# Taking ScalarE's sigmoid of i ahead of eight moves in the second chunk of a block

**Profile.** One profiled execution on the slowest core, in us unless ns is written; L12 is line 12 of the kernel. 1 busy time (PEld: TensorE's weight loads), 2 busy tenths in 40 slices (PEclk: granted clock), 3 DMA queues, 4 the chain that ended last, 5 costly groups with the idle time before them and its releaser, 6 DMA issues.

```text
span 546.3 us, 7437 instructions
## 1 busy us (share of the span) xinstructions
PE 521.4 (95%) x2598; PEld 443.0 (81%) x2598; DVE 440.3 (81%) x858; ACT 242.5 (44%) x490; POOL 68.5 (13%) x75
## 2 busy tenths in 40 slices
PE   7997799999999999999979999999999999999997
PEld 7885588998878887888758888799887898778887
DVE  6888999799678995899658998589976899587574
ACT  3653215321973239541665415933189222973020
POOL 3065220003000120001100011000210003000110
PEclk8999899999999999999989999999999999999999
DMA  7730021110401122002400124010140110000202
GB/s 269 259 127 33 7 98 57 40 41 37 154 1 40 59 76 99 1 40 77 154 2 1 38 77 154 1 39 6 72 155 0 40 58 21 1 0 2 77 2 77
DMA packets 15649, 34.00 MB, mean 62 GB/s; under 512 B 1664, under 2 KB 1664, under 8 KB 15488
## 3 DMA queue, kind: packets, MB, share of 16 engines
q1 hardware_dynamic: 15616, 33.61, 17.2%
HBM read 25.18 MB, written 8.42 MB: 62 GB/s over the span
## 4 chain that ended last, share of the span: by engine, by line
PE 46%; issue 22%; DVE 18%; ACT 10%; POOL 1%; DMA 1%; SPq 0%; DVEq 0%; POOLq 0%; ACTq 0%
PE psum_m L847 6%; PE psum_m L848 6%; PE psum_m L849 6%; ACT stats_bc L418 3%; PE psum_i L847 3%; PE psum_i L849 2%; PE psum_i L848 2%; PE psum_f L847 2%; PE psum_f L849 2%; PE psum_f L848 2%; PE psum_g L847 2%; ACT outb L418 2%; PE psum_g L848 2%; PE psum_g L849 2%; PE psum_t L847 2%
## 5 line engine op out<-in xcount | busy, mean ns | idle before, releaser
L847 PE MATMUL psum_i<-xnT_h,wproj_h 128*128 128x512 f32 x128 | 52.2, 408 | 13.5 <-DVE value L606 13.5
L847 PE MATMUL psum_m<-wffn_h,x2T_h 128*128 128x324 f32 x188 | 59.1, 314 | 0.0
L848 PE MATMUL psum_m<-wffn_l,x2T_h 128*128 128x324 f32 x188 | 58.3, 310 | 0.0
L849 PE MATMUL psum_m<-wffn_h,x2T_l 128*128 128x324 f32 x188 | 58.2, 310 | 0.0
L606 DVE TENSOR_TENSOR value<-psum_i,value 128x512 f32<-128x512 f32 x32 | 22.1, 690 | 42.1 <-ACT value L441 36.2
L847 PE MATMUL psum_f<-xnT_h,wproj_h 128*128 128x512 f32 (+1 forms) x132 | 51.6, 391 | 0.8 <-DVE xnT_l L590 0.7
L849 PE MATMUL psum_f<-xnT_h,wproj_l 128*128 128x512 f32 (+1 forms) x132 | 51.2, 388 | 0.0
L848 PE MATMUL psum_f<-xnT_l,wproj_h 128*128 128x512 f32 (+1 forms) x132 | 51.1, 387 | 0.0
L848 PE MATMUL psum_i<-xnT_l,wproj_h 128*128 128x512 f32 x128 | 51.0, 398 | 0.0
L849 PE MATMUL psum_i<-xnT_h,wproj_l 128*128 128x512 f32 x128 | 51.0, 398 | 0.0
L847 PE MATMUL psum_g<-xnT_h,wproj_h 128*128 128x512 f32 x128 | 50.9, 397 | 0.0
(11 more groups left out here) (174 smaller groups left out, 1273.7 us busy)
## 6 DMA issues: line engine op xcount, KB each, us to landing
x_seq<-in_x SPq DMA_DIRECT2D x7, 1024.0 KB, 5.4
xT<-in_xT SPq DMA_DIRECT2D x7, 1024.0 KB, 7.7
out<-outb SPq DMA_DIRECT2D x28, 256.0 KB, 2.0
stats_bc<-stats_row SPq DMA_DIRECT2D x7, 512.0 KB, 3.7
xn<-in_wffn SPq DMA_DIRECT2D x2, 648.0 KB, 5.1
x_seq<-in_x SPq DMA_DIRECT2D x4, 256.0 KB, 4.1
x<-in_wo SPq DMA_DIRECT2D x1, 1024.0 KB, 6.3
out<-x SPq DMA_DIRECT2D x4, 256.0 KB, 2.0
```

What stands on the lines that cost most here:

```text
L847: nc.tensor.matmul(dst, lh, rh, start=start and t == 0, stop=False)
L848: nc.tensor.matmul(dst, lh, rl, start=False, stop=False)
L849: last = nc.tensor.matmul(dst, ll, rh, start=False, stop=stop and t == len(terms) - 1)
```

**Starting point.**

| | before |
|---|---|
| time, median of 3 (lowest, highest) | 545.98 us (545.75, 547.07) |
| the profiled execution: its time; its span | 548.13 us; 546.3 us |
| TensorE (PE) busy | 521.4 us, 95% |
| VectorE (DVE) busy | 440.3 us, 81% |
| ScalarE (ACT) busy | 242.5 us, 44% |
| TensorE idle ahead of a product of i, ended by VectorE's silu | 13.5 us, 8 times |

**Reference program.**

```python
def attn(x):                                   # x is already layer-normalized
    i_raw, f_raw = x @ Wi, x @ Wf
    i = silu(i_raw) * sigmoid(-f_raw)
    a = sigmoid(f_raw)
    o = scan(a, i)                             # h[t] = a[t] * h[t-1] + i[t]
    g = x @ Wg
    rms = o * rsqrt(mean(o * o, -1) + EPS)
    return (rms * g_norm_weight * (g * sigmoid(g))) @ Wo

def ffn(x):                                    # x is already layer-normalized
    probs = softmax(x @ gate_w.T)
    w, idx = top_k(probs, 2); w = w / sum(w)
    wmat = scatter(w, idx) * 16.0              # tokens x 8 experts
    h = einsum('th,erh->etr', x, A)
    return x @ W.T + einsum('etr,eor->to', h * wmat.T[:, :, None], B)

x = x + attn(layernorm(x))
x = x + ffn(layernorm(x))
```

**Change tried.** In chunk 1 (the second) of every step whose previous block was transposed with moves, `put`, the sigmoid of i, is called ahead of the first eight moves. Chunk 0, the other eight moves of chunk 1 and all other instructions keep their order. No instruction is added or taken away.

```diff
                     forget(now, c)
                     if prev is None and c > 0:
                         split_weights((G_FFN0, G_WO, G_FFN1)[c - 1])
-                    if moves and c < 2:
+                    if moves and c == 0:
                         x2_moves(prev, c, (0, 1))
                     put(now, c)
                     if moves and c == 0:
                         x2_moves(prev, c, (2, 3))
+                    if moves and c == 1:
+                        x2_moves(prev, c, (0, 1))
                     if prev is None and c == 0:
                         split_weights(G3)
```

**Effect.** Run time stayed within half a per cent, down by 0.34%.

| | before | after |
|---|---|---|
| time, median of 20 runs (lowest, highest) | 547.38 us (545.45, 547.88) | 545.12 us (543.64, 546.34) |
| ratio | | 0.9966, 95% interval 0.9955 to 0.9977 |
| span of the profiled execution | 546.3 us | 542.2 us |

0.0034 of 547.4 us is a gain of 1.9 us, with an interval of 1.3 to 2.5 us. The spans differ by more, 4.1 us, but 2.3 us of that arises before the first product of i, in code that the change does not touch: among other things, VectorE waited 1.32 us for the load of the third tile of x in the profiled execution of before, and not at all in that of after. In the profiled executions of the six kernels of this study the first product of i starts between 14.1 and 16.5 us, and the runs of one kernel spread over 2.4 us and more. So in what follows the traces are compared by what happens after the start.

A forecast was written before the change was run, and what follows sets the result against it. Two chains side by side, TensorE's and that of VectorE waiting on ScalarE, were taken to bound the kernel. 545.98 - 1.3 + 0.5 = 545.2 us, or 544.7 without the extra cost; forecast 545.0 us, between 543.6 and 546.4.

The forecast's parts named there:

- Within 0.3%: Whole kernel: a time within 0.3% of the kernel before, chance 0.70, against 0.20 for faster and 0.10 for slower.
- The wait for the silu goes away: Before the third chunk's product of i: TensorE's wait for VectorE, 1.26 us, goes away in all six blocks with moves.
- In the middle blocks it comes back: Five middle blocks: the 1.26 us only moves to the attention output's first weight load, held by VectorE's addition; gain zero.
- The last block keeps 1.3 us: Last block: with no next block to normalize, TensorE leads, so its 1.32 us before the third chunk's i reaches the end.
- ScalarE pays 0.1 us per block, 0.5 us in all: Five middle blocks: the sigmoid, now followed by a move, may cost ScalarE's chain about 0.1 us each, 0.5 us together.
- The way to a much faster kernel, 538.7 us: Middle blocks: earlier scan and gating shorten VectorE's chain, up to 5 x 1.2 + 1.3 us gone; given little weight.

**Why the prediction was right, and which terms of it were mis-sized.**

The prediction was 545.0 us, from 545.98 us, that is 1.0 us less; 545.12 us was measured, but against 547.38 us in the same runs, and the ratio says 1.9 us less. So the gain was forecast at about half of what it was. The time agrees better than the difference does, and that is luck: the median of three from which the sum started was 1.4 us lower than that of the 20 runs. Within 0.3% was forecast as the likeliest class; the ratio of 0.9966 is just beyond it and its interval (0.9955 to 0.9977) holds both.

**Main cause.** The change removes TensorE's wait for the silu in six blocks, but only the last block keeps what it wins. With the new order in the last block alone the kernel took 0.9969 of the time before (1.7 us less), with it in the five middle blocks alone 0.9995 (interval 0.9984 to 1.0005). In a middle block VectorE works almost without a gap from the second low part of the transposed norm to the second final addition, 26.46 us before and 26.44 us after, and that chain starts behind ScalarE's last eight moves, which end no earlier: from the start of the sigmoid of -f in that chunk to the square behind the moves ScalarE took 8.61 us before and 8.59 us after. TensorE arrives 1.6 us earlier and waits for it. The last block has no next block to normalize. There, before the change, the weighted LoRA values (`hw`) were ready 4.4 us before TensorE came for them and the second final addition 3.4 us before, so TensorE does not meet the chain.

**The wait for the silu goes away: right.** All six waits in blocks with moves (0.84 to 1.32 us, 7.2 us in all) are gone.

**In the middle blocks it comes back: right, but not only where it was said.** The prediction had all of it come back at the first product with Wo, which was held by the final addition already. Only 0.4 to 0.5 us is lost there. In four of the five blocks 1.0 to 1.1 us is lost 11 us earlier, at the LoRA transposes, which now wait 0.8 to 0.9 us for `hw`, another link of the same chain of VectorE; in the fifth, which opens the loop's second pass, it is 0.4 us. Before the change TensorE reached that link about half a microsecond after it was ready, so no wait was visible there. That the chain is the cause was shown by shortening it: with the next block's statistics moved to VectorE's idle stretch as well, the kernel took 535.53 us, 0.9798 of the time before, and neither wait was left. The same move with the old order of ScalarE brought 0.9 us.

**The last block keeps 1.3 us: the right mechanism, a term that was too small.** It keeps 1.6 us. The term was the idle time that the trace of before has in the last block, in the row of the third chunk's product of i, 1.32 us. These are TensorE's rows there, before:

```profile
475.34 0.39 PE L847 MATMUL psum_f<-xnT_h,wproj_h 128*128 128x512 f32 x1
...
479.61 0.50 PE L847 MATMUL psum_i<-xnT_h,wproj_h 128*128 128x512 f32 x1 [1.32 <-DVE value L606]
479.95 0.39 PE L848 MATMUL psum_i<-xnT_l,wproj_h 128*128 128x512 f32 x1
...
482.52 0.42 PE L847 MATMUL psum_g<-xnT_h,wproj_h 128*128 128x512 f32 x1
```

From start to start, the wait cost 1.47 us: the products of f and i began 4.27 us apart before (475.34 to 479.61) and 2.80 us apart after. Matmuls follow each other every 0.23 us while each is recorded as 0.40 us long (the profile models their ends), so an idle stretch that is counted from the recorded end of the last one comes out about 0.15 us short. Another 0.14 us came after it. The second matmul of the product of i followed the first by 0.34 us and not by 0.23 us (479.61, 479.95), which makes 0.11 us, and 0.03 us was lost at the product of g, whose first weight load had stood idle for 0.20 us waiting for its bank. The Trainium skill says of busy time (Perfetto Trace Analysis, Identifying the Most-Contended Engine) that the busy share of matmuls is not a good measure of how close a kernel is to its limit, because pipelined instructions look smaller in the trace. In this trace they look larger than their share of the time, 0.40 us recorded for each 0.23 us, and so it is the idle time that comes out too small: 1.32 us recorded, 1.47 us lost.

**ScalarE pays 0.1 us per block, 0.5 us in all: wrong.** It pays nothing. In the chunk with the new order, from the sigmoid of -f to the square, it took 8.61 us before and 8.59 us after. Before the change a move did follow the sigmoid of i more slowly in the first chunk (0.62 us from start to start, against 0.49 us from sigmoid to sigmoid); in the second chunk with the new order it is 0.48 us. The five middle blocks together became 0.2 us shorter, not 0.5 us longer. With 1.6 us and 0.2 us in place of 1.3 us and -0.5 us the sum is 1.8 us, against 1.9 us by the ratio (interval 1.3 to 2.5 us).

**The way to a much faster kernel, 538.7 us: did not come about.** It wanted VectorE's chain to get shorter because its scan and gating start earlier. Counted from the block's start the scan did start 3.5 us earlier and the gating 2.4 us. VectorE then stood idle for 2.75 us until ScalarE's square was done, and the chain behind it started no earlier.

**What to carry to other kernels.**

Before a wait is taken away, follow the engine that was waiting to its next meetings with the same other engine, and compare there how long what it needs has been ready: if the other engine comes no earlier, the smallest such margin is what the engine keeps. Here a margin of zero at the product with Wo told that five of six blocks would give next to nothing, and margins of over 3 us in the sixth that it would keep its gain. When a wait moves instead of going away, look for idle time that the reordering opened on the engine that is now behind; moving 3.4 us of independent work of VectorE into it turned a change of 1.9 us into one of 11.1 us. And take the price of a gap between matmuls from start to start, not from the idle time in its row.

**What the runs showed of the hardware.**

VectorE's idle time in front of the silu in the first chunk of the third block with moves stands out; this block opens the second pass of the loop. The line of VectorE's timeline after the change:

```profile
272.60 0.69 DVE L608 TENSOR_TENSOR value<-psum_i,value 128x512 f32<-128x512 f32 x1 [5.87 <-issue]
```

The 5.87 us are put down to "issue": VectorE waited for nothing that the profile shows. Before it was 5.91 us, between 5.82 and 6.45 us in the four other kernels. Behind it stands the longest wait of TensorE in the loop (3.0 us after the change, in the second chunk, for the silu of the first), and that block is some 4 us longer than the others. The product of i right behind that wait took 4.45 us where it takes 2.80 us elsewhere; for most of it the granted clock was about 0.5, the level of 1.2 GHz. That is not what makes the block longer: in the kernel before, the product took 4.27 us, and with the new order in the last block alone, so with the old order here, it ran at a granted clock of 1.0 and took 2.89 us, while the block was 68.63 and 68.56 us long. The Trainium skill (Runtime: NRT & Kernel Launch, Instruction fetch mechanics) says that a taken branch out of the window of fetched instructions stops the engine until the target page has come. The place at the loop's jump fits that. TensorE passes its own jump there without a pause, and no run here took the loop away, so the cause of VectorE's pause is not shown.
